# Stage borders of a transformer layer on eight cores: order of the V product, loads and stores moved, product order in the FFN, wider compares

### What is the reference?

```python
def attn(x):                      # 16 heads of 128; every token attends over its own 16 heads
    q, k, v = split((x @ W_qkv))  # 2048 -> 3 x 2048
    w = softmax(einsum('bshd,bsHd->bshH', q, k) / sqrt(128))
    return einsum('bshH,bsHd->bshd', w, v) @ W_out + b_out

def quantize(w):                  # to -1, 0, 1
    return clip(round(w / (mean(abs(w)) + 1e-8)), -1, 1)

def ffn(x):                       # 2048 -> 5632 -> 2048
    return (sigmoid(x @ quantize(w1).T) * (x @ quantize(w2).T)) @ quantize(w3).T

x = x + layernorm(attn(layernorm(x)))
x = x + layernorm(ffn(layernorm(x)))
```

### What was edited?

- V: units run over tiles 0 to 3 with column blocks 0 and 1, then tiles 4 to 7 with both, then 8 tiles by blocks 2 and 3, then tiles 8 to 15. V is stored by one transfer a unit (rows of 1 KB, out of a ring of 8) instead of four (rows of 256 bytes); the change of layout is made by the loads, four a block instead of one. Loads of x and of the V weights are chained to each other. All Q/K evictions of the first half are on DVE. V loads for the second half are issued by POOL, behind the output weights.
- Absolute sums: fewer ahead of Q/K (28 instead of 36 loads), the last done by unit 185 instead of 191.
- Layernorm 2: two residual buffers for y, loaded up to two steps ahead, no wait for the residual before; the bias 4 units earlier; tiles 14 and 15 end inside FFN units 0 and 1; the order of the last output units lets the first raw weights be loaded 4 units earlier.
- FFN: product order p1 p5 p2 p6 p4(of the unit before) p3 p7; compares and subtractions 2048 wide (1024 and 512 before); pieces of w3 one in the second and one in the fourth unit of four; no late pieces in the first w3 unit.
- Hidden rows are loaded once p7 (not p4) of two units before is done, behind the first copy of ACT's unit instead of the third; w3's formed blocks come in the new order.
- Last tile: additions and stores in halves.

```diff
 def gam_count(pu):
-    if pu < 20:
+    if pu < 28:
         return 0
     if pu < 64:
-        return (pu - 19) * 36 // 44
+        return (pu - 27) * 28 // 36
     if pu < 128:
-        return 36 + (pu - 63) * 76 // 64
-    return min(2 * GJ, 112 + (pu - 127))
+        return 28 + (pu - 63) * 76 // 64
+    return min(2 * GJ, 104 + (pu - 127) * 72 // 58)
+def v_unit_of(pu):
+    if pu < 8:
+        return pu % 4, pu // 4
+    if pu < 16:
+        return 4 + (pu - 8) // 2, pu % 2
+    if pu < 32:
+        return pu % 8, 2 + (pu - 16) // 8
+    return 8 + (pu - 32) // 4, pu % 4
+NS, NP = 10, 7
+SLOT = {"p1": 0, "p5": 4, "p2": 2, "p6": 5, "p4": 3, "p3": 6, "p7": 1}
+PLACE = ({"p1": 0, "p5": 1, "p2": 2, "p6": 3, "p4": 4, "p3": 5, "p7": 6},
+         {"p1": 7, "p5": 0, "p2": 1, "p6": 2, "p3": 3, "p7": 5, "p4": 6})
-    yt = AT("yt", [128, D], BF16, 208384)
+    ytb = [AT("ytE", [128, D], BF16, 208384), AT("ytOa", [128, D], BF16, 192000), AT("ytOb", [128, D], BF16, 155136)]
 # sync_program
+            x_load(0)
+            for t, q in ((1, 0), (2, 2), (3, 3)):
+                sy.wait_ge(S[f"wv_in0_{q}"], 16)
+                x_load(t)
...
-                for h in range(4):
-                    sy.dma_start(out=v_scr[16 * tile:16 * tile + 16, 4 * n + h, :, :],
-                                 in_=vout[pu % 4][:, h * 128:(h + 1) * 128]).then_inc(S[f"v_st{pu % 4}"], 16)
+                sy.dma_start(out=v_scr[128 * tile:128 * tile + 128, 512 * n:512 * n + 512],
+                             in_=vring[pu % 8][:]).then_inc(S[f"v_st{pu % 8}"], 16)
...
+                sy.dma_start(out=xbuf(l)[:], in_=x_in[l, :, :]).then_inc(S[f"xr_in{l % 2}"], 16)
...
-                if l >= 1:
-                    sy.wait_ge(S["xr"], l)
-                sy.dma_start(out=yt[:], in_=y_scr[l, :, :]).then_inc(S["yt_in"], 16)
-                sy.dma_start(out=xbuf(l)[:], in_=x_in[l, :, :]).then_inc(S["xr_in"], 16)
+                sy.dma_start(out=ybuf(l)[:], in_=y_scr[l, :, :]).then_inc(S[f"yt_in{l % 2}"], 16)
...
-                    if l >= 2 and k == max(ln2_step(l) - 2, ln2_step(l - 2) + 2, ln2_step(l - 1) + 1):
+                    if 1 <= l < 15 and k == ln2_step(l) - 2:
                         ln2_load(l)
+                if k == 28:
+                    raw_load("slab", 0, 0, "pmm", U_WO1 + 28)
+                    raw_load("slab", 0, 1, "pmm", U_WO1 + 28)
...
             sy.wait_ge(S["p4"], 88)
-            f_load(0, 4)
-            f_load(0, 5)
-            f_load(0, 6)
+            f_load(0, "p4")
+            f_load(0, "p3")
+            f_load(0, "p7")
 # gpsimd_program, behind the loads of WO
+            for n in range(NB, 2 * NB):
+                gp.wait_ge(S["att_m"], n - 3)
+                for g in range(4):
+                    r = 32 * n + 8 * g
+                    gp.dma_start(out=Vb[n % 4][:, 128 * g:128 * (g + 1)],
+                                 in_=v_scr[r:r + 8, :].rearrange("t (h d) -> h t d", d=128)).then_inc(S[f"vg{n % 4}"], 16)
 # scalar_program
             def hid_loads(v):
-                sc.wait_ge(S["p4"], 88 + v - 1)
-                if v == 1:
+                sc.wait_ge(S["p7"], 87 + v)
+                if v in (1, 4):
                     for o in range(4):
-                        sc.wait_ge(S[f"h_st{o}"], 16 * 44)
+                        sc.wait_ge(S[f"h_st{o}"], 16 * (43 if v == 1 else 44))
...
                 e_copy(g, 0, "p1", bank_x(g))
+                if 88 <= g < 103:
+                    hid_loads(g - 87)
...
                 e_copy(g, 2, "p6", bank_x(g))
-                if 88 <= g < 103:
-                    hid_loads(g - 87)
 # vector_program
-                    nc.vector.tensor_scalar(W[SLOT_OF_BLOCK[b]][:], wraw(ws, b)[:], col(HP + h), None, ALU.is_gt).then_inc(S["quant"], 1)
+                    nc.vector.tensor_scalar(W[:, 2048 * h:2048 * (h + 1)], wraw(ws, h)[:], col(HP + w), None, ALU.is_gt).then_inc(S["quant"], 1)
...
                 elif q == 1:
-                    if pos >= 1 and i >= P0:
-                        p_steps(pa + 1, (0, 6, 11)[pos - 1], (6, 11, 16)[pos - 1])
+                    if i >= P0 and pos < 3:
+                        p_steps(pa, (0, 2, 5)[pos], (2, 5, 7)[pos])
+                    if pos == 3:
+                        q_steps(2 * i + 2, 0, 1)
 # tensor_program
-            for g in range(104):
...
-                product(g, "p1", 0, 0, bank_x(g), True)
...
-                product(g, "p5", 1, 4, bank_y(g), True)
-                if g >= 1:
-                    p4(g - 1)
...
-                product(g, "p6", 2, 5, bank_x(g), False)
...
-                product(g, "p2", 3, 1, ps[3], True)
...
-                product(g, "p3", 4, 3, bank_y(g), False)
...
-                product(g, "p7", 5, 2, bank_x(g), False)
+            for g in range(105):
...
+                    product(g, "p1", bank_x(g), True)
...
+                    product(g, "p5", bank_y(g), True)
...
+                    product(g, "p2", ps[3], True)
+                    if g == 1:
+                        turn2(15)
...
+                    product(g, "p6", bank_x(g), False)
                 if g >= 1:
+                    te.wait_ge(S["c22"], g)
+                    product(g - 1, "p4", bank_x(g - 1), False)
...
+                product(g, "p3", bank_y(g), False)
...
+                product(g, "p7", bank_x(g), False)
+                if g == 0:
+                    turn2(14)
```

More of the change, by code:

```diff
@@ L72, in c21_seen, with raw_index @@
     return "c21", (g + 1) // 2
[L75 to L85, removed]
+def raw_index(kind, n, h):
+    first = 2 * P0 + 2
+    if kind == "piece":
+        i = P0 + n // 2
+        return first + 3 * (i - P0) + (h if i < MP - 1 else 0)
+    if n < first:
+        return n
+    i = (n - 2) // 2
+    if n % 2 == 1:
+        return first + 3 * (i - P0) + 2
+    return first + 3 * (i - P0) + (1 - h)
+NS, NP = 10, 7
+LT_STEP = (1, 4)
+LT_PIECE = 1
+READY = (4, 10, 6, 6, 7, 8, 9)
+SLOT = {"p1": 0, "p5": 4, "p2": 2, "p6": 5, "p4": 3, "p3": 6, "p7": 1}
+FORM = {"p1": 0, "p5": 4, "p2": 1, "p6": 5, "p4": 6, "p3": 3, "p7": 2}
+PLACE = ({"p1": 0, "p5": 1, "p2": 2, "p6": 3, "p4": 4, "p3": 5, "p7": 6},
+         {"p1": 7, "p5": 0, "p2": 1, "p6": 2, "p3": 3, "p7": 5, "p4": 6})
 class Sems:
@@ L161, in build_program @@
     vout = [AT(f"vout{i}", [128, 512], BF16, 196096 + 1024 * i) for i in range(4)]
+    vring = [AT(f"vring{i}", [128, 512], BF16, 183808 + 1024 * i) for i in range(8)]
     gslot = [AT(f"gslot{i}", [128, 1024], F32, 200192 + 4096 * i) for i in range(3)]
@@ L194, in build_program, with wtmp, wraw, ybuf @@
     ftR = [AT(f"ftR{i}", [128, 1024], BF16, o) for i, o in enumerate((205824, 33792, 60928, 125440))]
[L195 to L203, removed]
+    xf = [AT("xfin0", [128, D], F32, 195584), AT("xfin1", [128, D], F32, 36352)]
+    btmpA = AT("btmpA", [128, 2048], BF16, 119296)
+    def wtmp(ws):
+        return btmpA if ws < 2 else btmp
+    def wraw(ws, h):
+        return rawA[h] if ws < 2 else raw[h]
+    def ybuf(l):
+        return ytb[0] if l % 2 == 0 else ytb[1 if l < 12 else 2]
     def half_of(l):
@@ L255, in x_load @@
                 sy.dma_start(out=xstg[t % 3][:], in_=x_in[t, :, :]).then_inc(S[f"x_in{t % 3}"], 16)
-            for t in range(7):
+            x_load(0)
+            for t, q in ((1, 0), (2, 2), (3, 3)):
+                sy.wait_ge(S[f"wv_in0_{q}"], 16)
+                x_load(t)
+            for t in range(4, 7):
                 x_load(t)
             for pu in range(64):
[L260 to L265, removed]
+                if pu in X_AFTER:
+                    x_load(X_AFTER[pu])
+                tile, n = v_unit_of(pu)
                 sy.wait_ge(S[f"pev{pu % 4}"], pu // 4 + 1)
-                for h in range(4):
-                    sy.dma_start(out=v_scr[16 * tile:16 * tile + 16, 4 * n + h, :, :],
-                                 in_=vout[pu % 4][:, h * 128:(h + 1) * 128]).then_inc(S[f"v_st{pu % 4}"], 16)
+                sy.dma_start(out=v_scr[128 * tile:128 * tile + 128, 512 * n:512 * n + 512],
+                             in_=vring[pu % 8][:]).then_inc(S[f"v_st{pu % 8}"], 16)
             def vb_load(n):
@@ L327, in sync_program @@
                         xr_store(l)
-                    if l >= 2 and k == max(ln2_step(l) - 2, ln2_step(l - 2) + 2, ln2_step(l - 1) + 1):
+                    if 1 <= l < 15 and k == ln2_step(l) - 2:
                         ln2_load(l)
[L332 to L338, removed]
+            ln2_load(15)
@@ L339, in w_job @@
+            raw_load("slab", 1, 0, "quant", LT_STEP[0] + 1)
+            raw_load("slab", 1, 1, "quant", LT_STEP[1] + 1)
+            xr_store(15)
+            for i in range(MP):
+                for ws in (2 * i + 1, 2 * i + 2):
+                    if ws == 2 and i == 0:
                         sy.wait_ge(S["turn2"], 2 * 16)
                         sy.wait_ge(S["xr_st0"], 16 * 8)
[L341 to L372, removed]
+                    if ws >= 2 and ws < 2 * MP:
```

(122 more changed lines are left out.)

440 lines of the change are left out of this document (204 added, 236 removed).

### Where does the old version spend its time?

How to read it: one execution, slowest core, us unless ns; L and a number is a source line. 1 busy time by engine, 2 the same in 40 slices (tenths; PEclk the granted TensorE clock), 3 DMA queues, 4 the chain that set the end, 5 groups by cost and what they waited for, 6 DMA issues and landing times.

```text
span 2919.9 us, 41881 instructions; the slowest of 8 cores (2883.4 to 2919.9 us)
## 1 busy us (share of the span) xinstructions
PE 2616.5 (90%) x12772; PEld 1204.1 (41%) x12772; DVE 1633.0 (56%) x2952; ACT 955.0 (33%) x2026; POOL 354.0 (12%) x628
## 2 busy tenths in 40 slices
PE   5799998999889776999999989999999779989997
PEld 2344443455345332444444434344444333434443
DVE  4230010344377455766668788888887477523544
ACT  0144444566456444555552222222222100001111
POOL 2000000000100121111111111111111111100111
PEclk9899999999999987999999999999999989999999
DMA  9586999999942766777775564555655878654665
GB/s 218 139 228 156 230 241 224 239 228 224 217 101 79 261 236 223 218 239 219 243 218 157 141 185 136 163 161 149 174 148 137 248 194 210 177 209 149 233 228 191
DMA packets 273483, 567.54 MB, mean 194 GB/s; under 512 B 92016, under 2 KB 139632, under 8 KB 260976
## 3 DMA queue, kind: packets, MB, share of 16 engines
q1 hardware_dynamic: 150000, 285.37, 30.6%
q10 hardware_dynamic: 59328, 181.69, 20.2%
q0 software_dynamic: 63936, 97.80, 18.6%
HBM read 517.31 MB, written 97.78 MB: 211 GB/s over the span
## 4 chain that ended last, share of the span: by engine, by line
PE 51%; DMA 26%; DVE 13%; issue 7%; ACT 2%; SPq 1%; ACTq 1%; DVEq 1%; POOL 0%; POOLq 0%
PE bank L1278 17%; PE bank L1284 14%; DMA gslot<-w 8%; PE bank L1161 7%; PE bank L1185 7%; DMA hf<-hs 5%; PE bank L1240 4%; DMA g<-w 3%; DMA w3f<-w3set 2%; DVE ht L1028 2%; DVE ws L904 1%; DMA v_scr<-vout 1%; DMA xE<-x 1%; DVE w3set L951 1%; DVE btmp L946 1%
## 5 line engine op out<-in xcount | busy, mean ns | idle before, releaser
L1278 PE MATMUL bank<-xf,ws 128*128 128x512 f16 x4928 | 1081.5, 381 | 80.2 <-DVE ht L1028 37.0
L1278 PEld LDWEIGHTS bank<-xf,ws 128*128 128x128 bf16 x4928 | 478.7, 98 | 681.8 <-issue 121.8
L1284 PE MATMUL bank<-fo,hf 128*128 128x512 fp8e4 x2464 | 545.0, 384 | 68.6 <-DMA hf<-hs 64.6
L670 ACT ACTIVATE et<-bank 128x512 f32<-128x512 f32 x312 | 184.5, 591 | 913.6 <-PE bank L1284 510.5
L1185 PE MATMUL bank<-xT,wring 128*128 128x512 f16 x2048 | 449.2, 379 | 11.7 <-ACT K L576 10.8
L1284 PEld LDWEIGHTS bank<-fo,hf 128*128 128x128 f16 x2464 | 242.9, 99 | 370.6 <-issue 89.2
L1185 PEld LDWEIGHTS bank<-xT,wring 128*128 128x128 bf16 x2048 | 198.3, 98 | 247.0 <-issue 15.6
L1161 PE MATMUL bank<-WV,xT 128*128 128x512 bf16 x1024 | 232.4, 389 | 29.3 <-ACT vout L569 18.3
L563 ACT ACTIVATE gslot<-gslot 128x1024 f32<-128x1024 f32 x176 | 185.5, 1054 | 194.2 <-DMA gslot<-w 185.3
L488 POOL DMA_DIRECT2D hs<-ht x176 | 147.6, 839 | 835.8 <-DVE ht L1031 711.8
L1161 PEld LDWEIGHTS bank<-WV,xT 128*128 128x128 f16 x1024 | 101.0, 100 | 154.3 <-issue 42.9
(11 more groups left out here) (125 smaller groups left out, 2174.5 us busy)
## 6 DMA issues: line engine op xcount, KB each, us to landing
gslot<-w ACTq DMA_DIRECT2D x176, 512.0 KB, 7.3
raw<-w SPq DMA_DIRECT2D x168, 512.0 KB, 6.0
g<-w ACTq DMA_DIRECT2D x176, 256.0 KB, 4.5
hf<-hs ACTq DMA_DIRECT2D x60, 704.0 KB, 9.6
wring<-wqk POOLq DMA_DIRECT2D x64, 512.0 KB, 8.8
raw<-w SPq DMA_DIRECT2D x112, 256.0 KB, 3.0
hs<-ht POOLq DMA_DIRECT2D x176, 128.0 KB, 4.4
fo<-w3f SPq DMA_DIRECT2D x14, 1408.0 KB, 13.5
```

Of the source, the lines that this page charges most:

```text
L670: nc.scalar.activation(eslot(g, x)[:], bank[:], AF.Copy).then_inc(S[("e1", "e5", "e2")[x]], 1)
L1278: mm = nc.tensor.matmul(bank[:], W[:, 128 * k:128 * (k + 1)], X[:, 512 * k:512 * (k + 1)], start=(first and k == 0), stop=(k == 7), skip_g ...
L1284: mm = nc.tensor.matmul(bank[:], H[:, 128 * k:128 * (k + 1)], F[:, 512 * k:512 * (k + 1)], start=(first and k == 0), stop=(k == MP - 1), s ...
```

### What were the times without the change?

| what | before |
|---|---|
| median of 3 runs (lowest to highest) | 2922.11 us (2911.13 to 2927.35) |
| the profiled execution: its own time, its span | 2921.47 us, 2919.9 us |
| spans of the 8 cores | 2883.4 to 2919.9 us |
| granted TensorE clock, mean of each core | 0.966 to 0.968 |
| busy: PE, DVE, ACT, POOL | 2616.5 (90%), 1633.0 (56%), 955.0 (33%), 354.0 us (12%) |
| moved by DMA | 567.54 MB, mean 194 GB/s |

### Did it help?

Faster: a run takes 1.5% less time than it did.

| what | before | changed |
|---|---|---|
| median, 5 runs each | 2925.01 us | 2887.27 us |
| the runs that the ratio is taken from | 2911.13 to 2930.76 us | 2869.24 to 2887.27 us |
| ratio | | 0.9848, 95% interval 0.9803 to 0.9893 |
| profiled execution: own time, span | 2921.47, 2919.9 us | 2887.27, 2885.6 us |
| busy PE, DVE, ACT, POOL | 2616.5, 1633.0, 955.0, 354.0 us | 2642.6, 1595.2, 939.1, 426.8 us |

The kernel became faster by 1.5%, 38 us between the medians, where 125 us were forecast; 2887 us lies above the range. (Other executions of the changed kernel, left out of the ratio, were disturbed, up to 3134.57 us.)

What follows compares the result with a forecast made beforehand. PE was taken to bound the kernel, its idle time being what can be won: 25 (V) + 25 (layernorm 2) + 40 (FFN) + 45 (hidden rows) - 10 = 125 us, so 2922 - 125 = 2797 us, likely between 2740 and 2860.

Steps and rivals of the forecast that it cites:

- V, 25 us forecast: V start: PE waits 21.4 us for a normalized tile and 18.3 us for V evictions; 25 of the 39.7 us won.
- a price of 18 us: Q/K stages: eight gamma loads of 0.5 MB move in, at 231 GB/s with DMA engines 98% busy, 18 us more.
- the sentence on how the time might end slower: Gamma loads in Q/K, POOL's V loads costing another 20 us, borders bound by transfers: 2960 us; slower by over 0.5%: 0.05.
- Layernorm 2, 25 us forecast: Layernorm 2: PE waits 50.8 us for turned rows; residual no longer between loads, its store still is; 25 us won.
- FFN, 40 us forecast: FFN: PE's 60.6 us behind DVE's last sums would shrink; 40 us won.
- both of its reasons: FFN: p4 has four products instead of two before its needed sum; DVE is no longer held by a piece store.
- Hidden rows and w3, 45 us forecast: Hidden rows, 64.6 us of waits: loads leave two products earlier, the first not waiting for the last stores; 45 us won.
- less 10 for later blocks: First w3 unit: p3's block is loaded second, behind a p4 ending two products later; an estimated 10 us lost.
- POOL's pace: V loads behind output weights: POOL issues four a block at about 839 ns, 3.4 us of each block.

### Why was the prediction wrong: the waits were followed to their first cause, not to the next?

The direction was right, the size was not: 125 us were forecast and 38 us measured. The main cause is the attention, 27.5 us longer, for which the sum had no term: the change moves loads into that stage, and its exponentials stand behind them. Next to it, V, layernorm 2 and the w3 stage gave 21.6 us where 85 were forecast, as a second limit stood just behind the wait that the change takes away, in w3 one that the change itself made.

- **V, 25 us forecast, 10.3 us measured.** The forecast counted on PE's waits for the first normalized tile (21.4 us) and for evictions held by V's stores (18.3 us). The second went, but the wait for turned rows of x grew from 6.4 to 18.9 us, and the first did not move. This is read from the traces; no run tried it.
- **Q/K and attention, no term, 27.5 us longer.** This is the step that failed most. The sum held nothing for the gamma loads (the weights of w1 and w2, read by ACT for their absolute sums) that the change moves into stages whose DMA engines are 98% busy; a price of 18 us stood only in the sentence on how the time might end slower, where it was worked out rightly (8 loads of 0.5 MB at 231 GB/s). The loads gate ACT, which waited 94.3 us for them instead of 39.6, and ACT holds the attention. They also eat what is won ahead of them: with the loads put back to their old places alone the attention began 19.5 us earlier than before, but PE waited up to 17 us of it at the first attention, and the attention still took 261.0 us. With 54 instead of 28 loads inside V, where the DMA engines were 67% busy before, the attention fell from 266.8 to 240.1 us and the kernel to 2840.52 us.
- **Layernorm 2, 25 us forecast, 2.1 us measured.** The forecast said that the residual no longer stands between one load and the next. It did stand there: the sync queue runs in order, and the store ahead of each load waits for that same residual, so a tile still took 12.3 to 12.6 us (12.1 to 12.3 before). With the loads ahead of the store the stage fell by 17.7 us and the kernel to 2851.26 us. The limit that the forecast did name, the store of the residual, is the one that comes after.
- **FFN, 40 us forecast, 47.4 us measured.** This term held, and so did both of its reasons. With p4 two products earlier again the stretch grew by 37.9 us, so the place of p4 is most of it. But only 31.3 of the 60.6 us of waiting for p4's sum came back with it, and DVE's wait for the stores of w3 pieces (71.1 us before) did not: the trace points to the spread pieces for the other half of the wait. The spread pieces and the wide compares were not run apart.
- **Hidden rows and w3, 45 us forecast less 10 for later blocks, 9.2 us measured.** The wait for hidden rows fell from 64.6 to 1.7 us, even more than forecast. The 10 us were for p3's block in the first w3 unit alone: PE waited 11.7 us for it on the slowest core, so that estimate was good, and with p4 two products earlier the stage was 13.9 us shorter. No price was put on the blocks ahead of it, of which p2's waits for the store of a piece that the change finishes only as w3 begins; all formed blocks together cost PE 22.3 to 30.5 us by core, against at most 2.8 before. Nor was it seen that the change leaves the late pieces one buffer where there were two: DVE waited 57 us for stores (3.4 before), with the evictions behind it. With two buffers, and the blocks in the order of use, the stage fell by 33 us and the kernel to 2835.64 us.
- **The V blocks of the second half** were suspected for POOL's pace (3.4 us of each block, from another transfer's 839 ns). That was wrong, an issue takes 0.56 us; but behind the weights they cost PE 11.7 to 24.6 us by core at that border, about what the waits there cost before (on core 4 8.7 us for the masked scores, 7.2 us for V, 3.2 us for E), so the stage won only 4.1 us.

With four corrections in one kernel (gamma loads inside V, the first V blocks ahead of the second half of the weights, layernorm 2's loads ahead of the store, two buffers and the order of use in w3) the time was 2786.84 us. That this lies 10 us from the forecast is chance, as it came about by other terms than those of the sum. It shows that about that much could be won; the change as it stands gives it back at these four places.

### What carries over to other kernels?

Before a wait is counted as won, look at what stands ahead of the freed instruction in the same in-order queue: a store with the same wait, a small load behind eight large ones, an eviction behind a wait for a store. Where loads are moved, write their price into the sum for the stage that they move into, above all where the DMA engines are already 95% busy, as here; a transfer moved out of a stage with room is paid in the one without. And when buffers are merged to make operations wider, count who now waits for the one that is left.

### What did the runs show of the hardware?

In the profiled execution of the changed kernel pairs of cores had a granted clock below full speed for a while: core 2 at 0.78 on average from 89 to 215 us and core 3 at 0.79, cores 6 and 7 at 0.81 from 1200 to 1280 us with PE busy throughout. On core 2 64 matmuls of V took 16.80 us in the first of these stretches, and 13.81 us from 252 us on. Neither the kernel before nor any experiment had such a stretch in its profile, so it is not put down to the change. The Trainium skill's page "TensorE: Matmul & The Clock Gate" (section "Seeing it yourself") tells of a limiter that takes a whole die to 13/16 of the clock soon after a third core starts dense matmuls. The profiled executions differ: with the gamma loads inside V the four cores 0 to 3, one die, all had a granted clock of 1.00 from 522 to 752 us, with PE busy for 229.9 to 230.0 of the 230 us, and where the clock fell in the changed kernel, it fell for two cores of a die and not for the others.
